# A graph-attention gather ring of eight groups, with gathers that wait for their index columns alone

## The edit

The ring and its landing semaphores have eight groups. GpSimd's loop issues two times four groups in a turn, with four more behind the loop, and a gather waits on `s_idx`, the count of index copies, with `passed` compared one group later and the count limited to all the copies there are. The index tile has nine groups: eight for the ring, and a spare one for the copies of visits without a gather.

```diff
-RUN_BIT, RUN = 15, 4
+RUN_BIT, RUN, RING = 15, 4, 8
...
+        def least_of(eng, a, b):
+            r = eng.alloc_register()
+            eng.reg_alu(r, eng.to_reg(a), eng.to_reg(b), ALU.min)
+            return eng.snap(r)
...
-                    idx = ph.sb("idx", [P, RUN * G], I32)
-                    rows = Borrowed(nc, tag + "_ring", flat, near.at).sb("rows", [P, RUN * G, 2 * F])
+                    idx = ph.sb("idx", [P, (RING + 1) * G], I32)
+                    rows = Borrowed(nc, tag + "_ring", flat, near.at).sb("rows", [P, RING * G, 2 * F])
...
-                    s_rows = [ph.sem(f"s_rows{g}") for g in range(RUN)]
+                    s_rows = [ph.sem(f"s_rows{g}") for g in range(RING)]
...
-                            total, _ = run_words(pool, 2, NW, (MOST_VISITS, MOST_VISITS))
-                            turns = in_range(pool.snap((total + 1) >> 2), 1, MOST_VISITS, "four groups in a turn, two before")
+                            total, repeats = run_words(pool, 2, NW, (MOST_VISITS, MOST_VISITS))
+                            turns = in_range(pool.snap((total + 1) >> 3), 1, MOST_VISITS, "eight groups in a turn, two before and four behind")
+                            every = in_range(pool.snap(total + repeats + RUN), RUN, 2 * MOST_VISITS, "index copies in all")
                             at = pool.alloc_register()
                             pool.reg_mov(at, 0)
-                            pool.wait_ge(s_idx, RUN)
-                            gather(0)
-                            gather(1)
-                            with pool.Fori(0, turns) as i:
+
+                            def four(q, first_slot, times):
+
                                 w = in_range(pool.snap(at), 0, NW, "windows")
                                 _, again = run_words(pool, 2, w, (MOST_VISITS, MOST_VISITS))
                                 there, again_next = run_words(pool, 2, w + 1, (1 << RUN_BIT, MOST_VISITS))
                                 more = not_below(pool, pool.snap(again_next - again), 0)
                                 at_once(pool, again, there, more)
                                 for n in range(2, 2 + RUN):
-                                    tell_landed((n - 2) % RUN, i + 1)
-                                    passed = is_less(pool, there, 4 * i + n - 2)
-                                    pool.wait_ge(s_m, 4 * i + n + 1 + again + passed * more)
+                                    tell_landed((first_slot + n - 2) % RING, times)
+                                    passed = is_less(pool, there, 4 * q + n - 3)
+                                    pool.wait_ge(s_idx, least_of(pool, 4 * q + n + 1 + again + passed * more, every))
                                     pool.sem_inc(s_seen, 1)
-                                    gather(n % RUN)
-                                passed = is_less(pool, there, 4 * i + 4)
+                                    gather((first_slot + n) % RING)
+                                passed = is_less(pool, there, 4 * q + 3)
                                 pool.reg_alu(at, at, pool.to_reg(passed), ALU.add)
+
+                            pool.wait_ge(s_idx, RUN)
+                            gather(0)
+                            gather(1)
+                            with pool.Fori(0, turns) as i:
+                                four(pool.snap(2 * i), 0, i + 1)
+                                four(pool.snap(2 * i + 1), RUN, i + 1)
+                            four(pool.snap(2 * turns), 0, turns + 1)
                             for g in range(2):
-                                tell_landed(g, turns + 1)
+                                tell_landed(RUN + g, turns + 1)
...
-                            dve.memset(rows[:, (RUN - 1) * G:RUN * G, :], 0.0).then_inc(s_init, 1)
+                            dve.memset(rows[:, (RING - 1) * G:RING * G, :], 0.0).then_inc(s_init, 1)
...
-                            def scores(slot, gathered, tile_next, v, g):
+                            def scores(slot, slot_idx, gathered, tile_next, v, g):
...
                                 dve.wait_ge(s_landed, gathered + 2)
-                                dve.tensor_copy(idx[:, bass.ds(slot, G)], src_i[:, bass.ds(tile_next + g * G, G)]).then_inc(s_idx, 1)
+                                dve.tensor_copy(idx[:, bass.ds(slot_idx, G)], src_i[:, bass.ds(tile_next + g * G, G)]).then_inc(s_idx, 1)
...
                                     for g in range(4):
-                                        gathered = not_below(dve, dve.snap(ahead_of + 4 * done + g), kept_one)
-                                        slot = in_range(dve.snap((gathered & (RUN - 1)) * G), 0, (RUN - 1) * G, "four slots")
-                                        scores(slot, gathered, tile_next, v, g)
+                                        group = dve.snap(ahead_of + 4 * done + g)
+                                        gathered = not_below(dve, group, kept_one)
+                                        slot = in_range(dve.snap((gathered & (RING - 1)) * G), 0, (RING - 1) * G, "eight slots")
+                                        next_one = dve.snap((gathered + RUN) & (RING - 1))
+                                        first_time = is_less(dve, kept_one, group)
+                                        slot_idx = in_range(dve.snap((RING + first_time * (next_one - RING)) * G), 0, RING * G,
+                                                            "eight slots, and one that nothing reads")
+                                        scores(slot, slot_idx, gathered, tile_next, v, g)
```

## The computation

```python
Q = (x @ WQ + bQ).reshape(num_nodes, HEADS, d_k)     # K and V likewise
query, key, value = Q[j], K[i], V[i]                 # i: source of an edge, j: its destination
bias = silu(edge_attr @ We1 + be1) @ We2 + be2
scores = jnp.sum(query * key, axis=-1) / math.sqrt(d_k) + bias
alpha = graph_softmax(scores, j, num_nodes)
weighted = (alpha[..., None] * value).reshape(-1, DIM)
attn_out = segment_sum(weighted, j, num_nodes)
return attn_out @ WO + bO
# of the layer after it, in the same pass:
out = segment_sum(x[src] + x[dst] + edge_attr, dst, num_nodes)
```

## Where the time went without the edit

| | us |
|---|---|
| time, median of 3 | 2852.07 |
| profiled execution: time | 2857.09 |
| profiled execution: span | 2855.3 |
| GpSimd busy | 1719.7 (60%) |
| VectorE busy | 1897.7 (66%) |
| TensorE busy, matmul | 2175.7 (76%) |
| attention's gathers, first to last start | 1664.7 to 2740.3 |
| GpSimd busy, 2300 to 2600 us | 223.84 of 300 |
| VectorE busy, 2300 to 2600 us | 175.45 of 300 |
| TensorE busy, 2300 to 2600 us | 200.25 of 300, granted clock 0.60 |

### Its profile

How to read it: one execution, slowest core, us unless ns; L and a number is a source line. 1 busy time by engine, 2 the same in 40 slices (tenths; PEclk the granted TensorE clock), 3 DMA queues, 4 the chain that set the end, 5 groups by cost and what they waited for, 6 DMA issues and landing times. The chain is left out here.

```text
span 2855.3 us, 67301 instructions
## 1 busy us (share of the span) xinstructions
PE 2175.7 (76%) x14142; PEld 1653.0 (58%) x14143; DVE 1897.7 (66%) x7115; ACT 665.6 (23%) x1207; POOL 1719.7 (60%) x1770
## 2 busy tenths in 40 slices
PE   2588888988888888886799847666676666666658
PEld 2355555555555555555699746555565555555647
DVE  7877777777777777756566656565565655565655
ACT  1333333333323233331000112222222222222210
POOL 0677777777777777740000156777767777777622
PEclk6799999999999999995799655565565666555558
DMA  2354545444544454452100033333333333333320
GB/s 63 111 141 130 142 129 143 130 139 130 143 130 139 127 141 130 140 109 61 32 1 1 22 68 78 80 85 82 85 79 81 85 85 81 84 83 83 79 45 13
DMA packets 433016, 264.85 MB, mean 93 GB/s; under 512 B 342822, under 2 KB 384661, under 8 KB 432949
## 3 DMA queue, kind: packets, MB, share of 16 engines
q0 software_dynamic: 68544, 171.40, 23.0%
q1 hardware_dynamic: 294418, 50.75, 9.3%
q10 hardware_dynamic: 69986, 41.88, 4.8%
HBM read 227.37 MB, written 15.97 MB: 85 GB/s over the span
## 5 line engine op out<-in xcount | busy, mean ns | idle before, releaser
L911 POOL DMA_INDIRECT edges_rows<-table,edges_idx x888 | 882.3, 994 | 308.1 <-issue 232.7
L2201 POOL DMA_INDIRECT all_arena<-table_kv,edges_idx x810 | 776.9, 959 | 301.7 <-issue 223.0
L1089 PE MATMUL edges_radial_ps<-edges_rows,edges_into_w 128*128 x1776 | 462.4, 397 | 94.4 <-SPq L928 75.4
L2413 PE MATMUL edges_acc<-edges_values,edges_into 128*128 128x136 f32 x1848 | 473.5, 421 | 9.6 <-DMA edges_values<-in_edge_attr 7.4
L998 DVE TENSOR_SCALAR edges_cell<-first_ramp,first_strip_key,first_key 128x400 bf16<-128x400 f16 x1184 | 452.5, 382 | 0.0
L1089 PEld LDWEIGHTS edges_radial_ps<-edges_rows,edges_into_w 128*128 128x128 f32 x1776 | 320.2, 191 | 219.3 <-issue 178.1
L2413 PEld LDWEIGHTS edges_acc<-edges_values,edges_into 128*128 128x128 f32 x1848 | 393.7, 300 | 35.5 <-DVE edges_values L2305 14.8
L2383 PE MATMUL edges_t_ps<-all_ident,edges_into 128*128 128x128 bf16 x930 | 146.0, 290 | 338.8 <-DVE edges_into L2278 333.4
L997 DVE TENSOR_SCALAR edges_low<-first_places,first_src_low 128x128 bf16<-128x128 bf16 x1184 | 329.4, 278 | 0.0
L2383 PEld LDWEIGHTS edges_t_ps<-all_ident,edges_into 128*128 128x128 bf16 x930 | 71.8, 121 | 378.1 <-DVE edges_into L2278 360.7
L2288 DVE COPY edges_idx<-all_arena x308 | 65.8, 214 | 318.8 <-issue 160.1
(11 more groups left out here) (393 smaller groups left out, 2482.2 us busy)
## 6 DMA issues: line engine op xcount, KB each, us to landing
edges_values<-in_edge_attr SPq DMA_DIRECT2D x924, 32.0 KB
all_arena<-all_arena ACTq DMA_DIRECT2D x50, 400.0 KB
edges_rows<-table,edges_idx POOLq DMA_INDIRECT x888
all_arena<-in_edge_attr ACTq DMA_DIRECT2D x51, 256.0 KB
all_arena<-table_kv,edges_idx POOLq DMA_INDIRECT x810
edges_bias<-bias_kept SPq DMA_DIRECT2D x308, 12.0 KB
bias_kept<-edges_bias_out ACTq DMA_DIRECT2D x52, 64.0 KB
radial<-edges_radial_out ACTq DMA_DIRECT2D x25, 130.0 KB
```

The costliest lines, as they stand in the source:

```text
L911: pool.indirect_dma_start(rows[:, n, :], None, table0, bass.IndirectOffsetOnAxis(ap=idx[:, n:n + 1], axis=0)).then_inc(s_rows[g], 16)
L1089: last = nc.tensor.matmul(radial_ps[:, 0:ROW0], into_w[:, h, j, :], rows[:, bass.ds(slot + h * G + j, 1), :].squeeze(1), start=False, stop ...
L2201: pool.indirect_dma_start(rows[:, n, :], None, table_kv, bass.IndirectOffsetOnAxis(ap=idx[:, n:n + 1], axis=0)).then_inc(s_rows[g], 16)
L2413: last = nc.tensor.matmul(acc[:, 0:2 * F + H2], into[:, g, j, :], values[:, h, j, :], start=False, stop=True, skip_group_check=True)
```

## Timing with the edit

The edit saved 0.51% of the run time.

The changed kernel takes 2835.15 us at the median (2828.87 to 2839.37, 5 runs) against 2850.73 us for the kernel before over the runs taken beside it: a ratio of 0.9949, 95% interval 0.9937 to 0.9962, 15.6 us by the medians. It is faster, by less than half of what was forecast.

What follows compares the result with a forecast made beforehand. The prediction took GpSimd's gathers to bound attention and counted 37 of 43.6 us of waits for VectorE's weighting as gain: 2852 - 37 = 2815 us, range 2805 to 2842 us.

Steps and rivals of the forecast that it cites:

- GpSimd's gathers as the bound: Attention stage, 1664.7 to 2740.3 us: 810 gathers at 947 ns plus 0.32 us of issue, 1,026 us of 1,077.
- I count 37 of the 43.6 us: GpSimd's 35 gather waits for VectorE's weighting, 43.6 us less their own issue, all on the path; 37 us counted as gain.
- for a little: Gathers after windows with three empty visits: VectorE may hold GpSimd up there briefly; no size given.
- The forecast's worked example: Gather at 2,210 us, 3.05 us late behind a weighting ending at 2,209.39; its column would be ready a window earlier.
- VectorE can lose some tenths per visit and still keep up: VectorE's visits: it can lose 44 us of slack and some tenths of a microsecond of register arithmetic per visit.
- the 158.5 us that VectorE waited over the whole stage: VectorE's waits for landed groups, 158.5 us, beside 160.1 us of issue with its own loop and register work.
- The way to the other side, 81 us for GpSimd's longer loop: GpSimd's doubled loop body no longer hides: 0.3 us for 270 groups, 81 us, giving 2896 us; slower by over 0.2%: 0.10.

## Looking back

### Why the forecast had the direction right and the size wrong

**Main cause of the outcome.** GpSimd's gathers bound the stage, and a gather now waits for an index copy at the start of VectorE's visit to the group four before it, and no longer for the weighting at that visit's end. That took the small waits away, about 21 us above the ordinary gap down to 3, and left the large ones: 33.2 us before and 30.0 after, in the four windows that begin with four visits without a gather (empty visits, for groups that are there already or match no node). GpSimd's idle time before gathers fell by 20.9 us, the stage by 18.7 us in the profiled pair, the kernel by 15.6 us at the medians. With the ring of eight and the new register work, but the old wait, the kernel took 2860.0 us against 2849.0 before: the ring by itself gained nothing. That the index column, copied four groups ahead, is what keeps the large waits was shown by copying it six ahead: against a control that differs only in copying four ahead, that idle time fell by 25.4 us, and the kernel from 2828.6 to 2817.2 us.

**GpSimd's gathers as the bound: right.** They are 810, at 947 ns before and 944 after, with 0.30 us between them; what cut their waits shortened the stage, as long as VectorE could follow. The Trainium skill says of such a DMA ("Perfetto Trace Analysis", "DMA Instruction — SWDGE (GPSIMD)") that the profiler's end is when the descriptors are written and not when the data are there. The trace fits: gathers follow one another every 1.25 us, and landing is a wait of its own, two groups later; 74 gaps of the kernel after are put down to it (22.6 us, the ordinary 0.30 us each), when the row of the gather that landed had long ended.

**"I count 37 of the 43.6 us": the step that failed.** The forecast took the sum of 43.6 us over 35 waits as one kind, and expected empty visits, of which it named three in a window, to hold GpSimd up only "for a little". It is two kinds. Four waits of 7.7 to 8.6 us make three quarters of it, 32 us, and of these only 3 us went; the other 12 us went, and so did 9 us of small waits that stood in the row "issue", which the forecast had taken for the ordinary gap (0.32 us a gather; the true one is 0.30). So 20.9 us of idle time were gained and not 37. The four last because VectorE is late by a window's start (5 us), four empty visits of 2.1 to 2.4 us and the next pass's start (1.5 us). Being allowed to skip the empty visits helps one group only, 3.75 us of GpSimd's work: the group after it needs a column that is copied behind them. With the new wait, but the empty visits counted as before the change, the kernel took 2831.4 us, the same as the whole change (2835.2), and waited 6.0 + 1.1 us in the window where the change waits 6.8. A list of the 35 waits by length, before summing them, would have shown the two kinds.

**The forecast's worked example: right, but not typical of the sum.** The wait of 3.05 us at 2,210 us, in a window with two empty visits, is one of those that vanished.

**"VectorE can lose some tenths per visit and still keep up": not settled.** The work that picks the spare place made empty visits 2.42 us long and not 2.11. On the kernel before, with its ring and its wait, this part alone made it 14 us slower (2864.9 against 2850.4 us), with 9 us more of idle time before gathers: the lag arises at window starts, where the 158.5 us that VectorE waited over the whole stage did not help. Under the new wait no such price shows: with that register work done once more, or with the column worked out in another way, visits were 2.47 and 2.56 us long, and the kernel took 2829.7 and 2828.6 us, no more than the changed kernel's 2835.2. These doses are small, so how much of it is left stays open.

**The way to the other side, 81 us for GpSimd's longer loop: it did not happen.** The ordinary gap between gathers is 0.30 us in both kernels, and with the ring of eight and the longer loop, but the old wait, the kernel took 2860.0 us, no more than with VectorE's part alone.

**Had the large waits gone too,** the kernel would have come near the forecast: with the index column copied six groups ahead it is 31.8 us faster than before (2817.2 against 2849.0 us), 20.4 of them with the control that copies four ahead and 11.4 by the two groups more. Even then 13.5 us of what GpSimd gained were lost at the end, where the last two windows have four empty visits each and VectorE finishes 23 us behind the last gather.

### What to carry to other kernels

A deeper buffer helps only as far as everything that a fetch needs is prepared as deep: look for what is still produced at the old distance, here the index column. An idle row "issue" can hold waits too, here 9 us of them. Before summing a row of waits as recoverable, list them by length and ask of each what its engine would wait for next; a hold that is let go often reappears one step later. And an engine's slack over a stage says nothing of the places where it is late: price added register work at those places.

### What the runs showed of the hardware

With a few register operations more ahead of each VectorE visit, back-to-back visits took 2.42 us and not 2.11, although VectorE had room in the stage as a whole; the row of fused register operations ahead of the index copy went from 57 to 134 ns at the median (616 of them for 308 visits). The same operations once more, into registers that nothing reads, added only 0.05 us (2.47 us), so the price is not one per operation; what sets it was not found. On GpSimd a minimum and a changed comparison ahead of each group did not show at all: the gap between its gathers, of 0.94 us each, stayed 0.30 us; why was not tested. From the start of an index copy to the start of the gather that it released went about 1.0 us (2108.09 to 2109.08, and 2097.20 to 2098.18 with a lead of six).
